# Writing out the expert loops of a conditioned mixture-of-experts kernel on all five engines

### What is the reference?

```python
w = weights[subjects]; b = bias[subjects]
y = einsum('bct,bcd->bdt', x, w) + b[:, :, None]     # 4096 tokens x 256
scores = softmax(y @ gate_w.T)
gate_vals, idx = top_k(scores, 6)                    # of 64 experts, at most 128 tokens each
h = silu(xe @ w1[e].T) * (xe @ w3[e].T)              # per expert, xe: its gathered tokens
routed[token] += gate_val * (h @ w2[e].T)
z = silu(y @ sw1.T) * (y @ sw3.T) @ sw2.T            # shared expert
out = x + routed + z
```

### What was edited?

The five loops over the experts become loops of the program that writes the kernel, so that every expert is in the instruction stream. The order of the instructions stays, and every wait count and tile index becomes a constant.

```diff
@@ -351,7 +351,7 @@
-            with sp.Fori(1, E // SLOTS - 1) as it:
+            for it in range(1, E // SLOTS - 1):
                 for slot in range(SLOTS):
                     load_w2(it * SLOTS + slot, slot)
                     load_w13(it * SLOTS + (slot + 2), (slot + 2) % SLOTS)
@@ -523,7 +523,7 @@
-            with pool.Fori(1, E // XS - 1) as it:
+            for it in range(1, E // XS - 1):
                 for slot in range(XS):
                     gather(it * XS + (XS + slot), slot)
                     scatter(it * XS + slot, slot % SLOTS)
@@ -698,7 +698,7 @@
-            with act.Fori(0, LOOPED // PER_LB) as it:
+            for it in range(LOOPED // PER_LB):
                 for j in range(LB):
                     steady(it * LB + (XS + j), j % SLOTS, it * (LB // SLOTS) + (XS + j + 1) // SLOTS,
                            silu_of=unit_at(it, piece(j)), round_of=unit_at(it, piece_before(j)), y_of=rows_at(it, piece(j)))
@@ -1008,7 +1008,7 @@
-            with dve.Fori(0, LOOPED // PER_LB) as it:
+            for it in range(LOOPED // PER_LB):
                 for j in range(LB):
                     steady(it * LB + (XS + j), j % XS, it * (LB // XS) + (XS + j) // XS,
                            gate_of=unit_at(it, piece(j)), left_of=unit_at(it, piece_before(j)),
...
@@ -1271,7 +1271,7 @@
-            with pe.Fori(0, LOOPED // PER_LB) as it:
+            for it in range(LOOPED // PER_LB):
                 for j in range(LB):
                     e = XS + j
                     steady(it * LB + e, j % XS, it * (LB // SLOTS) + (e - 1) // SLOTS, it * (LB // XS) + (e + 1) // XS,
```

### What did one profiled run look like?

The page is one execution under the profiler, slowest core; times in us unless marked ns, Lnnn a source line. Parts: engine busy times, 40 slices in busy tenths (PEclk is TensorE's granted clock), DMA queues, the critical chain, the costliest instruction groups (busy, mean ns, idle before and its releaser), DMA issues. The chain is left out here.

```text
span 396.4 us, 8641 instructions
## 1 busy us (share of the span) xinstructions
PE 324.5 (82%) x2259; PEld 291.9 (74%) x2259; DVE 283.5 (72%) x853; ACT 201.0 (51%) x472; POOL 236.4 (60%) x218
## 2 busy tenths in 40 slices
PE   0678888773857999999999996999999997899640
PEld 0567886762756988888889985999889996789540
DVE  0086879999974686777777863677877867844884
ACT  1356477667253655556466652565566645532300
POOL 5786837524145576878877875577887777660000
PEclk9999989698667999999999999999999999999995
DMA  5499847860564789899999987699999989759997
GB/s 192 120 335 314 272 161 235 270 230 10 152 194 123 172 198 266 214 246 236 217 237 249 257 224 162 181 237 245 217 228 250 246 211 276 150 59 297 349 365 266
DMA packets 63780, 87.86 MB, mean 222 GB/s; under 512 B 9632, under 2 KB 47232, under 8 KB 63744
## 3 DMA queue, kind: packets, MB, share of 16 engines
q1 hardware_dynamic: 50432, 66.45, 53.1%
q0 software_dynamic: 13312, 21.00, 27.0%
HBM read 60.95 MB, written 26.48 MB: 221 GB/s over the span
## 5 line engine op out<-in xcount | busy, mean ns | idle before, releaser
L516 POOL DMA_INDIRECT acc_dram<-front,wi x64 | 105.5, 1648 | 44.3 <-ACT front L679 12.5
L500 POOL DMA_INDIRECT back<-rows_dram,ri x56 | 62.3, 1112 | 19.5 <-issue 14.3
L917 DVE TENSOR_TENSOR ylo<-w,yhi 128x352 fp32r<-128x352 f32 x128 | 66.4, 520 | 5.1 <-ACT yhi L651 4.9
L1251 PE MATMUL bank<-w,front 88*128 88x256 f32 x256 | 65.9, 379 | 2.0 <-issue 1.4
L1137 PE MATMUL bank<-yhi,sw13hi 128*128 128x256 f32 (+1 forms) x192 | 57.3, 298 | 5.4 <-DVE hf L829 5.1
L1233 PE MATMUL bank<-yhi 128*128 128x352 f32 x128 | 51.0, 399 | 6.3 <-DVE ylo L917 6.3
L1137 PE MATMUL bank<-yhi,sw13lo 128*128 128x256 f32 (+1 forms) x192 | 56.2, 292 | 0.0
L1137 PE MATMUL bank<-ylo,sw13hi 128*128 128x256 f32 (+1 forms) x192 | 56.0, 291 | 0.0
L651 ACT CAST yhi<-w 128x704 fp32r<-128x704 f32 x64 | 50.6, 792 | 0.0
L1251 PEld LDWEIGHTS bank<-w,front 88*128 88x128 f32 x256 | 45.1, 189 | 5.9 <-issue 2.4
L679 ACT COPY front<-bank 128x256 f32<-128x256 f32 x64 | 23.8, 372 | 47.7 <-PE bank L1251 36.0
(11 more groups left out here) (116 smaller groups left out, 738.3 us busy)
## 6 DMA issues: line engine op xcount, KB each, us to landing
w<-w_t SPq DMA_DIRECT2D x64, 352.0 KB
w<-w_t SPq DMA_DIRECT2D x64, 176.0 KB
acc_dram<-zeros SPq DMA_DIRECT2D x15, 512.0 KB, 6.6
x_all<-x SPq DMA_DIRECT2D x8, 512.0 KB, 6.0
rows_dram<-front SPq DMA_DIRECT2D x8, 512.0 KB, 3.3
out<-x_all SPq DMA_DIRECT2D x8, 512.0 KB, 6.2
back<-acc_dram SPq DMA_DIRECT2D x6, 512.0 KB, 7.3
y_all<-acc_dram SPq DMA_DIRECT2D x6, 512.0 KB, 7.8
```

The lines of the kernel that those rows point to most:

```text
L500: pool.indirect_dma_start(xe[:, slot, :], None, rows_dram, bass.IndirectOffsetOnAxis(index, 0), bounds_check=N - 1, oob_is_err=False).then ...
L516: pool.indirect_dma_start(acc_dram[a], bass.IndirectOffsetOnAxis(wi[:, slot, 0:1], 0), ey[:, slot, :], None, bounds_check=N + CAP - 1, oob ...
L917: nc.vector.tensor_tensor(w13lo[slot % 2][:, k, :], w13[:, slot, k, :], w13hi[slot % 2].bitcast(F32)[:, k, :], ALU.subtract).then_inc(s["w ...
L1251: last = mm(ey_ps, ehT[0:IH, slot % 2, k, :], w2[:, slot, k, :], start=(k == 0), stop=(k == 1))
```

### How long did it take before?

| | |
|---|---|
| time, median of 3 runs | 397.25 us (395.94 to 397.41) |
| profiled execution: time, span | 398.18 us, 396.4 us |
| TensorE matmul busy | 324.5 us (82%) |
| VectorE busy | 283.5 us (72%) |
| GpSimd busy | 236.4 us (60%) |
| ScalarE busy | 201.0 us (51%) |
| mean granted TensorE clock | 0.944 |
| DMA, data | 87.86 MB, mean 222 GB/s |
| DMA, instruction queues | 0.23 and 0.18 MB |
| end of the chain of waits | TensorE L1153 until 381.17 us, then VectorE's sums L1026 and L1028 |

### Faster or slower?

Change in run time: -1.2%.

The kernel with the loops written out takes 392.01 us (median of 20), the kernel before 397.33 us (median of 20 beside it): a ratio of 0.988, 95% interval 0.986 to 0.991, or 5.3 us less. The profiled execution has a span of 387.5 us against 396.4 us, 8.9 us less, more than the medians differ. From the first to the last of the 64 down projections it is 216.55 us instead of 221.81 us, 5.3 us less.

A forecast was written before the change was run, and what follows sets the result against it. TensorE was taken to set the pace where the loops run. Removing 1.4 + 2.4 + 1.7 = 5.5 us at the jump, with about 0.5 us lost to accumulator loads, gave 392.2 us, between 389.5 and 395.3.

The forecast's parts named there:

- The place and the sum: Near 240 us, where the 24-expert loops jump back: TensorE's idle times and clock loss go, 1.4 + 2.4 + 1.7 = 5.5 us.
- accumulator loads at the end: At the kernel's end: about 0.5 us of the gain may be lost to accumulator loads that meet full DMA engines.
- The first term: Near 240 us: TensorE idles 1.40 us on nothing the trace shows, taken as its own jump; written out, this goes.
- all of TensorE's other waits among the experts were on ylo: Expert stage: the remaining TensorE waits, 3.1 us in six, are on ylo; any slight shortening by constant waits is left out.
- The clock: After the stops near 240 us: clock falls to half, 3.4 us at 1.2 GHz, about 1.7 us lost; written out, this goes.
- The other engines' jumps: Expert loops: the shorter jumps of GpSimd and SyncE stand behind engines with slack; no gain is counted for them.
- The strongest rival: Expert stage: longer program fetched over busy DMA engines, VectorE's 2.5 us stall returns two or three times, about 399.5 us; slower 0.06.

### Why was the prediction right, and which step of it was wrong?

**The main cause.** Nearly all of the gain is one event: VectorE no longer jumps back from the end of its 24-expert body to its start. In the kernel before, that jump stopped VectorE twice, 3.04 us at the first instruction of the second pass and 2.52 us after five operations of that pass. With VectorE's loop alone put back into the new kernel, the time was level with the kernel before (ratio 0.999, 0.996 to 1.003) and from the down projection of expert 30 to that of expert 32, around the jump, it took 14.5 us; with VectorE's loop alone written out in the old kernel it took 8.56 us, against 14.39 us before and 8.46 us with all five loops written out.

**The place and the sum: right.** The prediction put the gain at the jump near 240 us and summed 1.4 + 2.4 + 1.7 = 5.5 us of TensorE's time. Measured there: 14.39 - 8.46 = 5.9 us. The median fell by 5.3 us, to 392.01 us, where 392.2 us was forecast. That closeness is partly luck. The forecast took back 0.5 us for accumulator loads at the end, which no run shows: from the last down projection to the end it took 46.3 us after and 46.5 us before. The rest of the expert stage moved by -1.2 us in the middle and +2.1 us over the last eight experts between the two profiles.

**The first term, named wrongly.** The 1.40 us that TensorE idled on "issue" was taken for TensorE's own jump. It was VectorE's: with only TensorE's loop put back, TensorE had no such wait and the kernel took 391.2 us (ratio 0.988, 0.983 to 0.992); with only VectorE's loop put back, the wait was there again, 2.30 us, though TensorE had no loop. The rows would have told it: VectorE's copy into the operand ended at 241.34 us and TensorE began at 241.44 us. The sum survived since both readings remove the same 1.4 us when all five loops go at once. For a change to TensorE's loop alone the same reading would have forecast a gain that isn't there. The forecast also said that all of TensorE's other waits among the experts were on ylo; the same view has 3.4 us on VectorE's product L977, most of it in the last eight experts. The change did not shorten that wait (5.4 us after), and the sum had no term for it, so it did not suffer.

**The clock: right.** In the stretch after the second stop the granted clock was about half, which is the 1.2 GHz level (windows of the kernel before; us, busy time by engine, clock, DMA share):

```profile
237.90:240.90 3.00, 2.14 (x15) 1.94 (x15) 0.00 (x0) 0.70 (x2) 2.39 (x3) 1.00 0.87 202
242.50:245.00 2.50, 0.96 (x8) 0.67 (x6) 0.01 (x1) 1.32 (x3) 1.08 (x1) 1.00 0.45 137
245.90:249.40 3.50, 3.50 (x15) 3.50 (x16) 1.56 (x6) 0.32 (x1) 1.06 (x1) 0.52 0.79 179
```

VectorE is busy 0.00 and 0.01 us in the first two lines. TensorE, which had idled 1.40 and 2.44 us in the 6 us ahead, then ran 3.5 us at 0.52, so about 1.7 us were lost. In the new kernel the clock stays at 1.00 there.

**The other engines' jumps: right.** They were said to stand behind slack. ScalarE's jump alone, put back, cost ScalarE 0.25 us and the kernel nothing (392.3 us). With the loops of TensorE, ScalarE, GpSimd and SyncE all kept and only VectorE's written out, the place of the jump is clean; the time, 392.6 us (ratio 0.993, 0.989 to 0.998), leaves room for one or two microseconds that the four together may cost elsewhere. Against much more than that stands the kernel with only VectorE's loop back, in which the other four written out gained nothing (ratio 0.999).

**The strongest rival, that straight code has to be fetched and stops VectorE two or three times: it did not come.** VectorE's only wait on issue in the expert stage of the new kernel is 0.3 us, and the DMA queues for instructions carried 40 packets instead of 36. All of the increase is TensorE's: the queue q8 carried 19 packets instead of 14, and 14 again with TensorE's loop alone put back. Code that comes in order is brought in ahead of need here.

**What the stop is.** The traces point to a wait for code, though no run varied that by itself. The records of branches and register instructions, which the busy times leave out, show VectorE standing still right behind the branch that is taken back: branch at 236.36 us, next instruction of the loop at 240.72 us, 4.4 us later, the first 1.5 us of them covered by operations already handed over. With VectorE's loop alone put back into the new kernel it is 5.2 us (233.95 and 239.14 us). Behind ScalarE's branch it is 0.27 us and behind TensorE's 0.30 us. The second stop comes at the same place of the code in both kernels, ahead of the register instruction of line L826, the 14th recorded instruction of the pass. And a packet on the instruction queue q14 goes before each of the four stops' ends: the operation that was held up began 1.66, 1.78, 1.78 and 1.72 us after the packet had moved. In the kernel before the packets lie inside the stops (windows 237.8 to 239.4 and 242.5 to 243.8 us; packets, MB and share of the window):

```profile
q14 instruction: 1, 0.01, 2.9%
```

```profile
q14 instruction: 1, 0.01, 1.6%
```

From down projection 30 to 32 that queue moved three packets in each of the two kernels that jump back on VectorE, and one in the new kernel and in the one whose two VectorE loops run once each.

The Trainium skill, page "Runtime: NRT & Kernel Launch", section "Instruction fetch mechanics", says that instructions are brought in by DMA in order and ahead of time, that a taken branch to a page that is no longer held has to wait for a fetch, and that most engines hold 32 KiB of instructions (512) and TensorE 128 KiB (2,048). The trace agrees with the first two, by the packets and the stops above. The third does not by itself tell the engines apart here: counted with waits and register instructions, one pass has 397 records on VectorE, 300 on ScalarE and about 1,280 on TensorE, all under those figures, and yet VectorE alone is stopped. Why its code was no longer held is not shown, and no run here changes the length of a body. The busy instructions of one pass in the kernel before (551 and 549 on TensorE, 198 on VectorE, 125 on ScalarE):

```profile
153.00:241.00 88.00, 84.19 (x551) 75.07 (x549) 64.27 (x198) 49.87 (x125) 68.01 (x50) 1.00 0.92 236
```

The Trainium skill, page "Advanced Engine Details and Errata", section "Control Flow Timing", gives about 0.1 us for a compare-and-branch; the records of the branches themselves last 0.05 us on ScalarE, 0.06 us on VectorE and 0.25 us on TensorE in the kernel before. VectorE's 3.04 us is far from that, so its price is not the branch instruction.

**What stays open.** Over the last eight experts the new kernel took 2.1 us more than the old one (23.1 and 21.0 us). It was 22.9 us with VectorE's loop put back, though the stop was there too, so it doesn't follow from the missing stop. Every other profile lies at 22.7 to 23.5 us, also that of the old kernel with VectorE's loop alone written out (23.05 us), so the 21.0 us of the one profile of the old kernel is the exception; why, is not shown. In these experts TensorE waits for VectorE's product L977, and VectorE, ahead of that product, for scatters to land (5.9 us in the new kernel, 3.7 us in the old one).

### What carries over to other kernels?

Look at every engine's first instruction after a loop's jump back, not only at the bottleneck's: here the engine with 72% busy time held the price of the loop, 5.6 us of its own time for one jump, and the jumps of TensorE (82% busy) and ScalarE (51%) cost nothing that the time shows. Where the profile puts a wait to "issue", see which engine finished the operand in the last 0.1 us before the wait ended. In this kernel writing out VectorE's loop alone cleared the place of the jump (8.56 us instead of 14.39 us); whether it also brings the whole gain in time, its ratio of 0.993 (0.989 to 0.998) leaves open.

### What did the runs show of the hardware that was not expected?

A jump back stopped VectorE twice, not once: 3.04 and 2.52 us before, 3.94 and 1.74 us when its loop alone was put back, each time with the same five busy instructions between the two.

TensorE passed its own jump without a gap: its transposes began 0.86 us after the down projection ahead of the jump, as everywhere else. It ran its second pass without bringing its code in again: the instruction queue q8 moved no packet from 240 to 340 us in the kernel before and five with all loops written out, and over the whole kernel it moved 14 packets with TensorE's loop and 19 without, whatever the other engines did.
